# Gated cross-attention and a ternary feed-forward block: the first feed-forward group prepared inside the attention loop

**Profiler page.** The page is one execution under the profiler, slowest core; times in us unless marked ns, Lnnn a source line. Parts: engine busy times, 40 slices in busy tenths (PEclk is TensorE's granted clock), DMA queues, the critical chain, the costliest instruction groups (busy, mean ns, idle before and its releaser), DMA issues.

```text
span 811.9 us, 15222 instructions
## 1 busy us (share of the span) xinstructions
PE 775.7 (96%) x5746; PEld 455.5 (56%) x5746; DVE 647.6 (80%) x1154; ACT 462.5 (57%) x751; POOL 300.2 (37%) x247
## 2 busy tenths in 40 slices
PE   5879999999999999989999999999999999999995
PEld 4557777778778877634444444444444444444442
DVE  7668778887888688659969979889699698876765
ACT  2459785666656654545655565475466554654751
POOL 2341676979779886211203003003021030301100
PEclk9969999999999999999999999999999999999998
DMA  8079542235233230000110301202102003011011
GB/s 301 1 241 240 157 131 79 66 112 149 78 92 63 54 79 2 1 1 1 39 14 21 85 1 44 61 0 63 41 2 84 19 19 84 0 52 52 1 40 65
DMA packets 76596, 53.45 MB, mean 66 GB/s; under 512 B 61696, under 2 KB 62208, under 8 KB 76544
## 3 DMA queue, kind: packets, MB, share of 16 engines
q1 hardware_dynamic: 76544, 52.78, 22.9%
HBM read 29.69 MB, written 8.39 MB: 47 GB/s over the span
## 4 chain that ended last, share of the span: by engine, by line
issue 49%; POOL 7%; DVE 0%; POOLq 0%
POOL xs L1182 6%; DVE t L1370 0%; POOL grs L1191 0%; POOLq L1132 0%; POOLq L1182 0%; DVE t L1394 0%; POOL g_rs L1175 0%; POOL t L1170 0%; POOLq L1193 0%; POOLq L1180 0%; POOL t L1165 0%; DVE gr L1374 0%; POOLq L1190 0%; POOL t L1168 0%; POOLq L609 0%
## 5 line engine op out<-in xcount | busy, mean ns | idle before, releaser
L1218 PE MATMUL R<-wt,gw 128*128 128x512 f16 x1024 | 236.7, 379 | 0.0
L1288 ACT ACTIVATE gf<-Z 128x512 f32<-128x512 f32 x128 | 75.6, 590 | 177.7 <-PE Z L1207 177.7
L1218 PEld LDWEIGHTS R<-wt,gw 128*128 128x128 f16 x1024 | 99.4, 98 | 119.5 <-issue 0.8
L1332 DVE SCALAR_TENSOR_TENSOR gw<-gf,wsc,gw 128x512 f16<-128x512 f32 x128 | 103.0, 805 | 51.2 <-ACT gw L1294 51.1
L1207 PE MATMUL Z<-g_xt,wt 128*128 128x512 f16 x512 | 117.9, 379 | 1.1 <-PEq L609 1.1
L1207 PE MATMUL Z<-g_xt_odd,wt 128*128 128x512 f16 x512 | 117.7, 379 | 0.0
L1191 POOL TENSOR_TENSOR grs<-ge,neg_half 128x4 f32<-128x4 f32 x8 | 8.1, 1012 | 238.4 <-DVE ge L1366 238.4
L1294 ACT ACTIVATE gw<-gf,wsc 128x512 f16<-128x512 f32 x128 | 92.4, 722 | 4.4
L784 PE MATMUL psum<-wo,ot 128*128 128x512 f16 x384 | 88.1, 379 | 1.9 <-DVE ot L978 1.9
L1207 PEld LDWEIGHTS Z<-g_xt,wt 128*128 128x128 f16 x512 | 50.0, 98 | 62.0 <-issue 2.0
L1207 PEld LDWEIGHTS Z<-g_xt_odd,wt 128*128 128x128 f16 x512 | 50.1, 98 | 60.4
(11 more groups left out here) (166 smaller groups left out, 1207.9 us busy)
## 6 DMA issues: line engine op xcount, KB each, us to landing
xs<-x SPq DMA_DIRECT2D x16, 512.0 KB, 5.3
wt<-w_ffn SPq DMA_DIRECT2D x8, 1024.0 KB, 5.4
wc<-w_ffn SPq DMA_DIRECT2D x16, 512.0 KB, 4.7
out<-ob SPq DMA_DIRECT2D x28, 256.0 KB, 2.2
wt<-wk_t SPq DMA_DIRECT2D x1, 1024.0 KB, 6.0
wt<-wq_t SPq DMA_DIRECT2D x1, 1024.0 KB, 8.1
wt<-wv_t SPq DMA_DIRECT2D x1, 1024.0 KB, 11.1
wt<-wo_t SPq DMA_DIRECT2D x1, 1024.0 KB, 13.1
```

Source lines behind the costliest of these rows:

```text
L1218: last = mm(R[tt][:, :], gw[:, a, h, tt * P:(tt + 1) * P], wpr[:, h, :], start=(h == 0 and a == 0), stop=(h == HB - 1 and a == 1))
L1288: a_.activation(gf[:, h % GR], Z[h % NZ][:, :], ACT.Gelu, scale=1.0 / X_SCALE).then_inc(gelu_done, 1)
L1332: v.scalar_tensor_tensor(gw[:, 1, h, :], gf[:, h % GR], wsc[:, h:h + 1], gw[:, 0, h, :], ALU.mult, ALU.subtract).then_inc(gw_ready, 1)
```

**Old kernel.**

| | before |
|---|---|
| median of 3 runs | 814.09 us (814.0 to 814.63) |
| profiled execution, its time / its span | 813.43 / 811.9 us |
| TensorE busy | 775.7 us (96%) |
| VectorE busy | 647.6 us (80%) |
| ScalarE busy | 462.5 us (57%) |
| GpSimd busy | 300.2 us (37%) |
| DMA, mean | 66 GB/s |

**Task.**

```python
def xattn(query, kv):                       # softmax attention over 77 context rows
    q, k, v = query @ w_q.T, kv @ w_k.T, kv @ w_v.T      # split in 16 heads
    attn = softmax(einsum('bqhd,bkhd->bhqk', q, k) * 32 ** -0.5)
    return einsum('bhqk,bkhd->bqhd', attn, v).reshape(B, T, 512) @ w_o.T

def absmean(W):                             # ternary weights
    gamma = mean(abs(W)) + 1e-6
    return sign(W) * minimum(round(abs(W) / gamma), 1.0)

def ffn(x):                                 # 512 -> 2048 -> 512
    h = gelu(x @ absmean(W_fc).T)
    return layernorm(h, ln_w, ln_b) @ absmean(W_proj).T

x = x + tanh(g_xattn) * xattn(layernorm(x), ctx)
x = x + tanh(g_ffn) * ffn(layernorm(x))
```

**Change tried.** Pairs 3 and 4 of `x` are loaded in the setup block, and VectorE takes their statistics behind the first score shift. The sums of the weights' absolute values are spread, and the thresholds made, in the second half of pairs 2 and 4 instead of the first; the ternary chunks start one pair later. The first feed-forward group (pairs 0 and 1 after the attention) goes through the same pipeline as `x`, as pairs 16 and 17: statistics, power, scaling on ScalarE, low part on GpSimd, DMA transposes into `g_xt`. The TensorE transposes of that group and their copies go. Its first two products (`first_up`) stand in the last half and behind it, with the PSUM kept over both blocks; the feed-forward block starts with `column_sums` and the third product. A Gelu on one column ends ScalarE's attention program.

```diff
-            lent = g_xt[:].rearrange("p a k n -> p (a k n)").rearrange("p (b a k n) -> p b a k n", b=2, a=2, k=DB)
-            xts = (lent[:, 0], sb(att, "xt", [P, 2, DB, 2 * P], f16)[:])
-            qs = (lent[:, 1], sb(att, "q", [P, 2, DB, 2 * P], f16)[:])
+            lent_x = g_xt[:, 0].rearrange("p k n -> p (k n)").rearrange("p (a k n) -> p a k n", a=2, k=DB)
+            lent_q = g_xn[:, 0:2].rearrange("p t n -> p (t n)").bitcast(f16).rearrange("p (a k n) -> p a k n", a=2, k=DB)
+            xts = (lent_x, sb(att, "xt", [P, 2, DB, 2 * P], f16)[:])
+            qs = (lent_q, sb(att, "q", [P, 2, DB, 2 * P], f16)[:])
...
             def scale_x_on_act(i, s):
...
                 nc.scalar.wait_ge(ax_turned[s], 16 * i - 32)
-                tile = xs[:, ds(i, 1), s, :].rearrange("p a n -> p (a n)")
-                nc.scalar.activation(xn[:, s, :], tile, ACT.Identity, bias=shift[:, s:s + 1], scale=rs[:, s:s + 1])
+                again = isinstance(i, int) and i >= NP
+                tile = xs[:, ds(i - NP if again else i, 1), s, :].rearrange("p a n -> p (a n)")
+                full = nc.scalar.activation(xn[:, s, :], tile, ACT.Identity, bias=shift[:, s:s + 1], scale=rs[:, s:s + 1])
+                if again:
+                    full.then_inc(g_xn_ready, 1)
...
                         sp.dma_start(xs[:, 2], x_v[:, 2]).then_inc(x_in, 16)
+                        for i in (3, 4):
+                            sp.wait_ge(x_in, 16 * i - 32)
+                            sp.dma_start(xs[:, i], x_v[:, i]).then_inc(x_in, 16)
...
-                CHUNKS = (0, 0, 1, 1, 1, 2, 1, 1, 1, 2, 1, 1, 1, 2, 1, 0)
+                CHUNKS = (0, 0, 0, 1, 2, 1, 1, 2, 1, 1, 2, 1, 1, 2, 1, 0)
...
                         def turn_x(i, s):
 
                             sp.wait_ge(ax_lo, 2 * (i - 2) + s + 1)
-                            sp.wait_ge(q_prod, 2 * i - 2)
-                            sp.dma_start_transpose(xts[i % 2][:, :, :, s * P:(s + 1) * P].rearrange("p a k n -> p (a k) n"),
+                            if i < NP:
+                                sp.wait_ge(q_prod, 2 * i - 2)
+                                to = xts[i % 2][:, :, :, s * P:(s + 1) * P]
+                            else:
+                                sp.wait_ge(q_prod, 2 * NP)
+                                to = g_xt[:, :, :, (2 * (i - NP) + s) * P:(2 * (i - NP) + s + 1) * P]
+                            sp.dma_start_transpose(to.rearrange("p a k n -> p (a k) n"),
                                                    axh[:, s].rearrange("p a n -> p (a n)")).then_inc(ax_turned[s], 16)
 
-                        load_x(3)
                         load_sum(0)
                         load_chunk(0)
                         load_chunk(1)
-                        sp.wait_ge(x_in, 32)
-                        load_x(4)
                         for i in range(NP):
-                            if i + 2 < NP:
-                                turn_x(i + 2, 0)
-                                turn_x(i + 2, 1)
+                            turn_x(i + 2, 0)
+                            turn_x(i + 2, 1)
                             if i < PW:
                                 load_sum(2 * i + 1)
...
                         for i in range(NP):
-                            if i + 2 < NP:
-                                x_low(i + 2)
+                            x_low(i + 2)
                             if i >= 2:
                                 add_branch(2 * i - 4)
-                            if i + AHEAD < NP:
+                            if i + AHEAD < NP + 2:
                                 rstd(i + AHEAD)
-                            if i in (PW // 2, PW):
-                                pool.wait_ge(thr_made, 2 * i // PW)
-                            if i == NP - 2:
-                                group_rstd(0)
...
-                        def transpose_group(tt):
-
-                            pe.wait_ge(g_xn_ready, tt + 1)
-                            if tt == 1:
-                                pe.wait_ge(g_xt_ready, 1)
+                        def first_up(h):
+
+                            for s in range(2):
+                                pe.wait_ge(ax_turned[s], 16 * NP)
+                            pe.wait_ge(w_done, NCHUNK // 2)
+                            to = psum[:, 512 * Z_BANKS[h]:512 * (Z_BANKS[h] + 1)]
                             for k in range(DB):
-                                last = nc.tensor.transpose(GROUP[tt][:, k * P:(k + 1) * P], g_xn[:, tt, k * P:(k + 1) * P], ident[:])
-                            last.then_inc(g_xt_prod, 1)
+                                for a in range(2):
+                                    last = mm(to, wfc[:, k, h * P:(h + 1) * P], g_xt[:, a, k, :],
+                                              start=(k == 0 and a == 0), stop=(k == DB - 1 and a == 1))
+                            last.then_inc(z_prod, 1)
...
                             transpose_p(n - 1, 1 - s)
-                            transpose_group(s)
                             transpose_o(n - 2, s)
+                            if s:
+                                pe.wait_ge(q_ready, 2 * NP)
+                                first_up(0)
                             weigh_v(n - 1, 1 - s)
...
-                            half(i, 0, i % 2, gamma={PW // 2: 0, PW: 1}.get(i))
-                            half(i, 1, i % 2)
+                            half(i, 0, i % 2)
+                            half(i, 1, i % 2, gamma={PW // 2: 0, PW: 1}.get(i))
...
                         transpose_o(NL - 1, 0)
-                        transpose_group(2)
-                        transpose_group(3)
+                        first_up(1)
                         weigh_v(NL, 1)
...
-                            half(i, 0, i % 2, norm_ahead=(i + AHEAD < NP))
-                            half(i, 1, i % 2, norm_ahead=(i + AHEAD < NP))
+                            half(i, 0, i % 2, norm_ahead=(i + AHEAD < NP + 2))
+                            half(i, 1, i % 2, norm_ahead=(i + AHEAD < NP + 2))
                         last_half(0)
                         last_half(1)
                         o_out(NL - 2, 1, NL)
                         p_high(NL, 1)
                         o_high(NL - 1, 0)
-                        group_high(2)
-                        group_high(3)
                         o_high(NL, 1, at=OT_LAST)
+                        a.activation(gelu_pad[:], osc[:], ACT.Gelu)
...
                             shift_scores(n, s)
                             if gamma is not None:
                                 thresholds(gamma)
-                            stats(i + 1, s)
+                            if not known:
+                                dve.wait_ge(x_in, 32)
+                                norm_x(AHEAD, for_pool=True)
+                                dve.wait_ge(aseq, 2 * AHEAD + 2)
+                            if stats:
+                                stats(i + 1, s)
...
                     def group(g, par, first=False):
                         if first:
-                            pe.wait_ge(g_xt_ready, GT)
+                            column_sums()
                         else:
                             pe.wait_ge(x_turned[0], 16 * GT * g)
                             pe.wait_ge(x_turned[1], 16 * GT * g)
-                        for h in range(LEAD):
+                        for h in range(NZ if first else 0, LEAD):
                             up(g, par, h, first)
-                            if first and h == 2:
-                                column_sums()
```

More of the change, by code:

```diff
@@ L80, in sb @@
             return stack.enter_context(nc.sbuf_tensor(name, shape, dt))
-        def bank(stack, name, n=1):
-            return stack.enter_context(nc.psum_tensor(name, [P, n * 512], f32))
         def sem(name):
@@ L122, in build @@
         pieces, fseq = sem("f_pieces_made"), sem("f_dve_seq")
-        gseq, g_ve_ready, g_rs_ready, g_xn_ready, g_xt_prod, g_xt_hi, g_xt_ready = (sem("f_" + n) for n in (
-            "ln_seq", "ve_ready", "rs_ready", "xn_ready", "xt_product", "xt_hi", "xt_ready"))
+        gseq, g_ve_ready, g_rs_ready, g_xn_ready, z_prod = (sem("f_" + n) for n in (
+            "ln_seq", "ve_ready", "rs_ready", "xn_ready", "z_product"))
+        Z_BANKS = (6, 0)
         def norm_x(i, for_pool=False):
@@ L153, in norm_group @@
             last.then_inc(gseq, 1)
-            nc.vector.wait_ge(gseq, 2 * g + 1)
+            nc.vector.wait_ge(gseq, 2 * g - 1)
             nc.vector.memset(pad[:], 0.0)
@@ L158, in norm_group @@
             last.then_inc(gseq, 1)
-            nc.vector.wait_ge(gseq, 2 * g + 2)
+            nc.vector.wait_ge(gseq, 2 * g)
             nc.vector.tensor_scalar(g_ve[:], g_mv[:, :, 1], LN_EPS, X_SCALE ** -2, ALU.add, ALU.mult).then_inc(g_ve_ready, 1)
         def scale_group(g, tiles=range(GT)):
-            nc.vector.wait_ge(g_rs_ready, g + 1)
+            nc.vector.wait_ge(g_rs_ready, g)
             for tt in tiles:
```

(41 more changed lines are left out.)

**Effect.** Run time stayed within half a per cent, up by 0.33%.

| | before | changed |
|---|---|---|
| median of 10 runs | 814.73 us (814.0 to 817.51) | 818.06 us (816.45 to 818.81) |
| ratio to before, 95% interval | | 1.0033 [1.0019, 1.0047] |
| profiled execution, its time / its span | 813.43 / 811.9 us | 818.56 / 816.8 us |

The runs of before in this table lie up to 3.5 us apart. The traced execution of before is faster than each of its ten runs, and that of the changed kernel is slower than its median, so the two traces differ by 4.9 us where the medians differ by 3.3.

A forecast was written before the change was run, and what follows sets the result against it. TensorE was taken to bound the kernel, busy in nearly every slice. From 814.1 us, gains of 7.8 and losses of 11.6 gave 817.9, say 818.0 us; range 812.0 to 822.5.

The forecast's parts named there:

- TensorE loses 9.0 us between the last projection and the next scores: Attention's end: pair 16's turn waits for all 32 projections, ScalarE's queued work follows; scores 10.5 us after 319.95, not 1.5.
- the turn's landing: Attention's end, within the 9.0 us loss: pair 16's DMA transpose lands 4.2 us after issue.
- The rest of the chain: ScalarE after the turn lands: two scalings 1.6, branch 0.7, probability copies 1.4, exp 1.3, query copy 0.6, split 0.7 us.
- The last weight chunk, late behind the turns, costs 1.8 us and the lower clock 0.8: Sync queue: chunk lands 3.9 us after issue, GpSimd takes 7.8, residual add 1.8 late; idle may lower TensorE's clock, 0.8.
- Losses of 11.6 us in all: Sum of the losses at the attention's end: 9.0 us of TensorE, 1.8 for the late chunk, 0.8 for the clock.
- The sums' wait of 3.9 us goes: Attention loop: TensorE's two waits for the weight sums vanish, as the fourth sum is done half a period later; 3.9 us.
- The two moved products are worth 3.5 us: Feed-forward start: 16 matmuls moved ahead of the block, roughly where sixteen transposes and a wait stood; about 3.5 us gained.
- The early loads bring 0.4 us: Loop's start: little gain, as the first query projection runs at the lower clock and ScalarE still awaits the first turned pair.
- The rival: Attention's end: catch-up overlaps TensorE's work, turn costs only 4.2 us, chunk nothing; 810.5 us; chance of any faster result 0.18.

**Why the prediction was right, term by term.**

The forecast was 818.0 us, slower than before; 818.06 us were measured, ratio 1.0033. The main cause of the slowdown is one wait. The first feed-forward tiles go through the attention pipeline as pairs 16 and 17, and the turns of pair 16 (its DMA transposes) wait for all 32 query projections, the last of which ends at 317.67 us. ScalarE's scaling of pair 17 waits for those turns, and the branch, the probabilities and the query copies that TensorE needs stand behind that scaling in ScalarE's program; the last weight chunk stands behind the turns in the sync queue. With that wait lowered to 30 projections and nothing else altered, the kernel took 805.53 us, 1.24% under before (ratio 0.9876 [0.9842, 0.991]): the rest of the change is a gain, and the one wait turned it into a loss.

- *TensorE loses 9.0 us between the last projection and the next scores.* Right in its chain, high by about 1.2: the scores start 9.35 us after the projection in the changed kernel and 1.54 with the wait lowered, a loss of 7.8. The term mis-sized most was the turn's landing: 4.2 us was read from one turn of the kernel before, in a stretch with weight chunks loading; these landed after 3.2, and the median of all 28 turns in the trace of before is 3.1. The rest of the chain, from the scaling's start to the scores, was forecast at 6.3 us and took 5.9.
- *The last weight chunk, late behind the turns, costs 1.8 us and the lower clock 0.8.* Low, and the 0.8 was put down without a row: against the kernel with the wait lowered, the next half of a pair lost 3.0 us and the stretch up to tile 29's output projection 1.3. With the chunk's load put ahead of the turns (814.21 us, ratio 0.9986), 3.4 us of the loss went, so chunk and clock are not separate terms: the second wait also lowered the clock for what followed it. The clock by rows: from 317.67 to 323.35 TensorE was idle, the granted clock was 0.80 in 320 to 325 us, and the weighted values there took 2.17 us instead of 1.33; it was 0.66 in 335 to 340, after the second wait of 2.5 us, and the scores there took 1.34 us instead of 0.78. These are stretches partly at 1.2 GHz instead of 2.4.

The windows of the changed kernel (stretch, its length, then busy us of each engine, granted clock, DMA share, GB/s), and the same stretch with the turns' wait lowered:

```profile
320.00:325.00 5.00, 1.62 (x13) 1.25 (x14) 1.28 (x3) 3.88 (x7) 0.58 (x1) 0.80 0.72 166
...
335.00:340.00 5.00, 4.50 (x57) 3.23 (x57) 4.13 (x8) 2.27 (x4) 4.65 (x10) 0.66 0.55 105
```

```profile
320.00:325.00 5.00, 4.69 (x33) 2.98 (x29) 4.02 (x6) 2.08 (x5) 5.00 (x4) 1.00 0.02 5
...
335.00:340.00 5.00, 5.00 (x31) 3.13 (x31) 1.95 (x4) 2.30 (x5) 1.27 (x1) 1.00 0.00 0
```

The Trainium skill (TensorE: Matmul & The Clock Gate, Part 1: The HAM clock gate) says that an idle array falls to half its clock; the trace agrees, by the 0.80 and 0.66, and by 0.52 in 60 to 65 us, around the end of the wait of 5.6 us at the loop's start.

- *Losses of 11.6 us in all.* 12.1 measured, as 43.55 us against 31.5 us from the last projection to the feed-forward block, with and without the long wait. 8.7 of it stay when the chunk's load is out of the way: ScalarE's wait and the lower clock behind it.
- *The sums' wait of 3.9 us goes.* 3.4 went: 0.5 us of it stays in the trace. Alone on the kernel before, the new place of the sums gave 810.55 us (ratio 0.9941 [0.9918, 0.9964]), a gain of 3.4 us by the spans and 4.8 by the ratio.
- *The two moved products are worth 3.5 us.* Low: the feed-forward block shrank from 459.3 to 455.6 us, 3.7, and the attention's tail, with the wait lowered, from 32.7 to 31.5 us, 1.2 more: before, output projections had waited 1.9 us for VectorE (1.56 of it in one piece), whose program had the group's copies ahead of what they needed, and that wait is gone. Its row in the trace of before:

```profile
338.18 2.76 PE L784 MATMUL psum<-wo,ot 128*128 128x512 f16 x12 [1.56 <-DVE ot L978]
```

- *The early loads bring 0.4 us.* Not shown either way. In the changed kernel's trace they cost 1.1: the second pair's projection starts at 67.59 instead of 66.47 us. ScalarE waited until 56.8 for the first turned pair, as it had until 57.1, so TensorE, early now, waited 5.6 us in one piece, and what came next ran at the lower clock (scores 1.34 us instead of 0.78). But with the same early loads and the chunk's load moved, the projection starts at 65.98 us, in an execution whose loop began 0.9 us earlier, so the sign of this term differs between traces. With those loads put back the kernel took 816.95 us (ratio 1.002 [1.0006, 1.0035]) instead of 818.06 (1.0033 [1.0019, 1.0047]): the intervals overlap, and the early loads show no gain.

Sum by the traces: 3.4 + 3.7 + 1.2 - 1.1 = 7.2 us of gains, 12.1 of losses, 4.9 us in all, which is 816.8 - 811.9. The forecast had 7.8 and 11.6. That the median came out within 0.1 us of the forecast is partly luck: several terms were off by about 1 us and in both directions, and runs of one kernel spread over more than 2 us. The base moved too: the forecast was 3.9 us above a median of 814.1, and the measured one is 3.3 us above 814.73.

The rival, that ScalarE's catch-up would overlap TensorE's work and the turn cost only its landing time (810.5 us), fails on program order: all that TensorE waits for stood behind the scaling in ScalarE's queue. The scaling started at 321.12 us, the branch at 322.54, and TensorE's first matmul after the gap at 323.35.

**What to carry to other kernels.**

When a pipeline is run past its end, work out each wait again from what is overwritten: a wait for "all projections there are" looks safe, but every engine and every transfer queued behind it in program order then waits with it. Here the exact dependency, the last reader of the memory that is overwritten, was two counts lower. The loop's own rule (2i - 2 projections for pair i) gives those 30 for pair 16 too; the change had put 32 in its place. Those two counts were worth 12 us, more than the whole change gained. A load that has no part in such a wait belongs ahead of it in its queue.

**What the runs showed of the hardware beside that.**

- A DMA transpose of 128 x 1024 halves within the chip landed 3.1 to 3.3 us after issue at the loop's end, in line with the median of 3.1 us over the 28 of the kernel before; one of those took 4.2 in a stretch with 512 KB loads, and the slowest 8.4; whether loads are the reason was not tried. The sync engine's own row for one such issue shows 1.2 to 1.3 us. The Trainium skill (Perfetto Trace Analysis, Per-instruction lifecycle) says that the data movement of a DMA falls outside the reported window of its instruction; the trace agrees: 1.26 us of issue, 3.2 us to landing.
- TensorE's clock at the loop's start differs between executions of the same start: the loop's first 24 projections took 4.41 and 4.32 us in two kernels and 2.79 in a third, whose start is the same code (granted clock in 45 to 50 us: 0.51, 0.52 and 1.00). Counted from the loop's start nothing of these 1.6 us was left at the weighted values (15.0 us after it, 14.9 in the changed kernel), since TensorE then waited 6.6 us instead of 5.6; a clock gained ahead of a wait is lost in it.
